# A recurrence and an attention tail: one VectorE operation moved, two GpSimd copies dropped, scores of both groups moved up

**Profiler page.** One profiled execution on the slowest core, in us unless ns is written; L12 is line 12 of the kernel. 1 busy time (PEld: TensorE's weight loads), 2 busy tenths in 40 slices (PEclk: granted clock), 3 DMA queues, 4 the chain that ended last, 5 costly groups with the idle time before them and its releaser, 6 DMA issues.

```text
span 928.3 us, 48570 instructions
## 1 busy us (share of the span) xinstructions
PE 710.6 (77%) x18366; PEld 581.0 (63%) x18366; DVE 785.8 (85%) x5662; ACT 421.7 (45%) x2027; POOL 468.3 (50%) x2177
## 2 busy tenths in 40 slices
PE   3667677788788788787787787787787787787775
PEld 1423232347777777777777777777777777777752
DVE  5567677319999999999999999999999999999964
ACT  2436666634444444444444444444444444444431
POOL 6312222115656666656656665656656656656620
PEclk9669999995555555555555555555555555555568
DMA  8233100000000000000000000000000000000001
GB/s 239 77 100 102 58 6 4 3 0 4 5 4 5 4 4 4 4 4 4 4 4 5 4 5 4 5 4 4 4 5 5 4 4 5 4 5 4 5 2 47
DMA packets 9891, 17.59 MB, mean 19 GB/s; under 512 B 3386, under 2 KB 6264, under 8 KB 9528
## 3 DMA queue, kind: packets, MB, share of 16 engines
q1 hardware_dynamic: 8392, 13.03, 5.0%
q10 hardware_dynamic: 1264, 1.44, 0.5%
HBM read 4.62 MB, written 1.26 MB: 6 GB/s over the span
## 4 chain that ended last, share of the span: by engine, by line
DVE 52%; PE 20%; ACT 16%; issue 6%; DMA 3%; SPq 2%; ACTq 1%; POOL 0%; DVEq 0%; POOLq 0%
PE psum L1018 10%; ACT tst L500 8%; DVE tst L679 6%; DVE tst L683 6%; DVE base L696 5%; DVE cub L688 4%; DVE p L699 4%; DVE gsum L668 4%; DVE u L674 3%; DVE q L702 3%; ACT rz L482 3%; PE psum L1128 3%; DVE lin_dp L709 2%; DVE q_raw L702 2%; PE psum L1191 2%
## 5 line engine op out<-in xcount | busy, mean ns | idle before, releaser
L1018 PE MATMUL psum<-tst,cpl_parts 128*128 128x8 bf16 x12288 | 422.2, 169 | 135.2 <-ACT tst L500 130.3
L1018 PEld LDWEIGHTS psum<-tst,cpl_parts 128*128 128x128 bf16 x12288 | 378.2, 105 | 168.6 <-ACT tst L500 152.1
L1002 PE MATMUL psum<-hst,whh_parts 128*128 128x24 bf16 (+2 forms) x4608 | 158.7, 174 | 8.1 <-DVE hst L664 3.8
L1002 PEld LDWEIGHTS psum<-hst,whh_parts 128*128 128x128 bf16 x4608 | 143.2, 104 | 15.6 <-issue 4.0
L500 ACT ACTIVATE tst<-q 128x16 f32<-128x16 f32 x256 | 55.1, 215 | 170.8 <-DVE q L702 170.8
L873 DVE TENSOR_REDUCE mx<-psum 128x2 f32<-128x512 f32 x128 | 85.4, 686 | 31.3 <-PE psum L1095 30.0
L679 DVE TENSOR_TENSOR tst<-tst 128x16 f32<-128x16 f32 x512 | 88.7, 173 | 27.4 <-ACT tst L500 22.4
L683 DVE TENSOR_TENSOR tst<-tst 128x16 f32<-128x16 f32 x512 | 96.5, 189 | 0.0
L696 DVE SCALAR_TENSOR_TENSOR base<-cub,lin 128x16 f32<-128x16 f32 x512 | 92.5, 181 | 0.0
L373 POOL TENSOR_TENSOR lin_qd<-drive_half,q 128x16 f32<-128x16 f32 x128 | 28.5, 223 | 101.4 <-DVE q L787 101.1
L503 ACT ACTIVATE sq<-q 128x16 f32<-128x16 f32 x384 | 78.4, 204 | 0.0
(11 more groups left out here) (189 smaller groups left out, 1439.2 us busy)
## 6 DMA issues: line engine op xcount, KB each, us to landing
qs<-q_parts SPq DMA_DIRECT2D x48, 64.0 KB, 2.0
ks<-k_parts SPq DMA_DIRECT2D x48, 64.0 KB, 2.0
mask<-in_cond ACTq DMA_DIRECT2D x1, 1024.0 KB, 5.3
xn<-in_x SPq DMA_DIRECT2D x1, 1024.0 KB, 7.4
qs<-fill SPq DMA_DIRECT2D x2, 512.0 KB, 7.8
ks<-fill SPq DMA_DIRECT2D x2, 512.0 KB, 10.6
result<-pt SPq DMA_DIRECT2D x4, 256.0 KB, 2.6
whh<-in_L_cond_W_hh SPq DMA_DIRECT2D x1, 768.0 KB
```

The lines of the kernel that those rows point to most:

```text
L1002: mm = nc.tensor.matmul(gh_ps[:, j, 0:g, :], whh_parts[:, w, k, P * j:P * j + P], h_up[:, 0:g, k, :], start=(w == 0 and k == 0), stop=(w = ...
L1018: mm = nc.tensor.matmul(couple_ps[:, o, :], cpl_parts[:, w, k, P * o:P * o + P], t_up[:, g, k, :], start=(g == 0 and w == 0 and k == 0), s ...
```

**Starting point.**

| what | value |
|---|---|
| time, median of 3 runs (lowest to highest) | 944.16 us (936.57 to 946.71) |
| the profiled execution's own time | 930.13 us |
| its span in the profile | 928.3 us |
| mean granted TensorE clock | 0.608 |
| busy: VectorE / TensorE matmuls / GpSimd / ScalarE | 785.8 / 710.6 / 468.3 / 421.7 us |
| chain that ended last, by engine | VectorE 52%, TensorE 20%, ScalarE 16%, issue 6% |
| one step, from tanh of an evaluation to the same in the next step | 499.83 to 505.14 us |

**Reference program.**

```python
def cell(h, x):                       # layer 1, 128 steps in a row
    gi = x @ W_ih + b_ih
    gh = h @ W_hh + b_hh
    r, z = sigmoid(i_r + h_r), sigmoid(i_z + h_z)
    n = tanh(i_n + r * h_n)
    return (1.0 - z) * n + z * h

def _derivative(q, p, drive, coupling, bias):   # layer 2, four times in each of 128 steps
    dq = q - q ** 3 / 3.0 - p + drive + tanh(q) @ coupling.T + bias
    dp = EPSILON * (q + ALPHA - BETA * p)
    return dq, dp
# _rk4_step: dq1..dq4, then q, p += DT / 6 * (d1 + 2 * d2 + 2 * d3 + d4), clipped to +-20

# layer 3
scores = jnp.einsum('bqd,bkd->bqk', q, k) * sqrt_dk_inv
scores = scores * hmask + (1.0 - hmask) * -1e+30
attn = jax.nn.softmax(scores, axis=2) * vmask
out = jnp.tile(attn @ v, (1, 1, num_header)) @ Wo
```

**Patch.** In the loop, `u` of the fourth evaluation moves on VectorE from ahead of `lin_q4` to behind the third part of tanh, and the wait for `q_mix` now stands ahead of that for q. GpSimd no longer copies a step's gate inputs and x into small tiles (`pool_gru_inputs`); the operations that used the copies read the big tiles. In the last stage TensorE does keys, queries, values and scores of both groups ahead of the first group's transposed scores, VectorE makes both `k3` first, and the scores' banks in PSUM and the waits that guard them are changed to fit.

```diff
@@ GpSimd
-        def pool_gru_inputs(pool, t):
-
-            nc.gpsimd.tensor_copy(gi_n[:], gi[:, t, 4:6, :]).then_inc(gi_n_ready, 1)
-            nc.gpsimd.tensor_copy(x_now[:], xs[:, t, :, :]).then_inc(x_now_ready, 1)
...
-            pool.wait_ge(gi_n_ready, t + 1)
-            nc.gpsimd.tensor_tensor(n_in[:], rhn[:], gi_n[:], ALU.add).then_inc(n_in_ready, 1)
+            nc.gpsimd.tensor_tensor(n_in[:], rhn[:], gi[:, t, 4:6, :], ALU.add).then_inc(n_in_ready, 1)
...
-            pool.wait_ge(x_now_ready, t + 1)
             pool.wait_ge(h_ready, t + 1)
-            nc.gpsimd.tensor_tensor(x2[odd][:], x_now[:], hst[:, 0, :, :], ALU.add).then_inc(x2_ready, 1)
+            nc.gpsimd.tensor_tensor(x2[odd][:], xs[:, t, :, :], hst[:, 0, :, :], ALU.add).then_inc(x2_ready, 1)
@@ VectorE, evaluation four
+            dve.wait_ge(q_mix_ready, i + 1)
             dve.wait_ge(q_ready, n)
-            dve_u(dve, qe[3], pv[3])
-            dve.wait_ge(q_mix_ready, i + 1)
             nc.vector.scalar_tensor_tensor(lin_q4[:], qe[3][:], 1.0 / 3.0, q_mix[:], ALU.mult, ALU.add).then_inc(lin_q4_ready, 1)
...
             dve_lin(dve, STEP[3], pv[3], lin_q4).then_inc(lin_ready, 1)
             dve_t_part3(dve, n)
+            dve_u(dve, qe[3], pv[3])
             dve.wait_ge(lin_ready, i + 1)
@@ the last stage
-        t3_bank, s3_bank, st3_bank = bank[4:8], bank[2:6] + [bank[0], bank[6], bank[0], bank[6]], bank[2:6]
+        t3_bank, s3_bank = bank[4:8], bank[2:6] + [bank[0], bank[6], bank[2], bank[3]]
+        st3_bank = [bank[4], bank[5], bank[0], bank[6], bank[2], bank[3], bank[4], bank[5]]
...
             dve_k3(0)
+            dve_k3(1)
             for g in range(4):
                 dve_max3(g)
             dve_nm3(0)
-            dve_k3(1)
...
                 if q and first == 2:
-                    pe.wait_ge(mx3_ready, b)
+                    pe.wait_ge(mx3_ready, 2)
...
-                if q:
-                    pe.wait_ge(pt3_ready, b - 2)
+                if (q, first) == (0, 2):
+                    pe.wait_ge(mx3_ready, 6)
+                if (q, first) == (1, 2):
+                    pe.wait_ge(pt3_ready, 2)
...
-                if q == 0:
-                    pe.wait_ge(mx3_ready, 7)
-                else:
-                    pe.wait_ge(mx3_ready, 8)
...
-            keys3(0)
-            queries3(0)
-            values3(0)
+            for q in range(2):
+                keys3(q)
+                queries3(q)
+                values3(q)
             scores3(0)
             scores3(2)
-            keys3(1)
-            queries3(1)
-            values3(1)
+            scores3(4)
+            scores3(6)
             queries3_again(0)
+            queries3_again(1)
             max_rows3(0)
             scores3_t(0)
             scores3_t(2)
-            scores3(4)
-            scores3(6)
-            queries3_again(1)
             max_rows3(1)
             scores3_t(4)
             scores3_t(6)
```

More of the change, by code:

```diff
@@ L133, in build @@
         z_new = sb("z_new", [P, HALF, B])
-        gi_n = sb("gi_n", [P, HALF, B])
-        x_now = sb("x_now", [P, HALF, B])
         x2 = [sb(f"x2_{k}", [P, HALF, B]) for k in range(2)]
@@ L225, in build @@
             sem("h_rest_ready"), sem("h_part3_ready"), sem("gh_ready"), sem("gi_slot_ready"), sem("gsum_ready"))
-        rz_ready, rhn_ready, gi_n_ready, n_in_ready, n_ready = (
-            sem("rz_ready"), sem("rhn_ready"), sem("gi_n_ready"), sem("n_in_ready"), sem("n_ready"))
+        rz_ready, rhn_ready, n_in_ready, n_ready = (
+            sem("rz_ready"), sem("rhn_ready"), sem("n_in_ready"), sem("n_ready"))
         z_not_ready, zh_ready, z_new_ready, h_ready = sem("z_not_ready"), sem("zh_ready"), sem("z_new_ready"), sem("h_ready")
-        x_now_ready, x2_ready, drive_ready, drive_half_ready, drive_sixth_ready = (
-            sem("x_now_ready"), sem("x2_ready"), sem("drive_ready"), sem("drive_half_ready"), sem("drive_sixth_ready"))
+        x2_ready, drive_ready, drive_half_ready, drive_sixth_ready = (
+            sem("x2_ready"), sem("drive_ready"), sem("drive_half_ready"), sem("drive_sixth_ready"))
         q_ready, t_ready, t_rest_ready, t_part3_ready, sq_ready, cub_ready, base_ready, couple_ready = (
@@ L384, in pool_rk @@
             if more:
-                pool_gru_inputs(pool, i + 1)
                 pool_gru_gates(pool, i + 1)
@@ L466, in _ @@
             pool.wait_ge(ones_filled, 1)
-            pool_gru_inputs(pool, 0)
             pool_gru_gates(pool, 0)
@@ L639, in act_pt3 @@
                 act.wait_ge(st3_ready, b + 1)
-                nc.scalar.activation(pt3[:, b, :], st3_bank[b % 4], ACT.Exp).then_inc(pt3_ready, 1)
+                nc.scalar.activation(pt3[:, b, :], st3_bank[b], ACT.Exp).then_inc(pt3_ready, 1)
             act.wait_ge(consts3_ready, 1)
@@ L1271, in scores3_t @@
                     pe.wait_ge(q3m_ready, q + 1)
-                if q:
-                    pe.wait_ge(pt3_ready, b - 2)
+                if (q, first) == (0, 2):
+                    pe.wait_ge(mx3_ready, 6)
+                if (q, first) == (1, 2):
+                    pe.wait_ge(pt3_ready, 2)
                 for t in range(2):
                     for g in (first, first + 1):
-                        mm = nc.tensor.matmul(st3_bank[g][:, D * t:D * t + D], k3[rows_of(g), q, P * t:P * t + P],
+                        mm = nc.tensor.matmul(st3_bank[4 * q + g][:, D * t:D * t + D], k3[rows_of(g), q, P * t:P * t + P],
                                               q3m[rows_of(g), q, :], start=True, stop=True)
```

**Forecast.** The prediction took VectorE as busiest in the 128 steps, but waiting for TensorE at each evaluation's end. It counted 6 us from the loop and 2 to 2.5 from the last stage, sum 8 us: 936 us, 80% range 929 to 944.

**Effect.** Run time stayed within half a per cent, down by 0.46%.

Timed side by side, the changed kernel took 933.93 us and the kernel before 936.64 us (medians of 20 runs each); the ratio is 0.9954, with a 95% interval of 0.9932 to 0.9976. By the ratio the change is worth 4.3 us of 936.64, between 2.2 and 6.4; 8 us were forecast. The medians are over all runs; the ratio leaves disturbed ones out, such as one of 2286.25 us of the changed kernel.

What follows compares the result with a forecast made beforehand.

Steps and rivals of the forecast that it cites:

- evaluation four loses 0.06 us per step: Loop, evaluation four: first matmul to q_raw takes 0.90 us against 0.84 in the others, as tanh's second part starts late.
- this shortens the loop by 6 us: Loop, 128 steps: both edits together recover most of 0.06 us a step, at best 7.7 us; 6 counted.
- u behind the third part gains little by itself: Loop, evaluation four: moving u frees 0.07 to 0.09 us, but the rest of h still needs GpSimd's h.
- The forecast's way to a slower time: Loop: moved u pushes base, third part of h and p_raw past the last matmul; 0.1 us a step, about 955 us; 0.06.
- the copies' worth is indirect: Loop, GpSimd's idle time: without the copies gsum, rz and h come up to 0.1 us earlier, so tanh's second part can follow.
- the last stage gives 2 to 2.5 us: Last stage: first group starts about 1 us later, but sums come near 910 instead of 912.45, gaining 2 to 2.5 us.

**Why the prediction was right on the range and wrong on the loop.**

Some terms first. Each of the 128 steps has four evaluations, and each of these ends when VectorE writes q (`q_raw` in the fourth) from the sum of TensorE's 24 coupling matmuls. h is the GRU's state: GpSimd makes it, and VectorE then makes its "rest" and its "third part", the second and third of the three bf16 parts that the GRU's matmuls use.

The main cause: the gain comes from the last stage alone, and the loop's two edits cancel. In the last stage the second group's scores no longer stand behind the first group's transposed scores, and the softmax's sums start 18.4 us behind the loop's end in place of 20.2. With the last stage's change alone the kernel took 0.9943 of the time before (0.9911 to 0.9976); with the loop's change alone 1.0001 (0.9969 to 1.0034). Inside the loop, moving u cost about what dropping GpSimd's copies won: without the copies and with u in its old place the loop took 671.2 us, with both edits 679.1, with u moved and the copies kept 684.4, and 678.8 with neither (one profile each; profiles of the same loop differ by up to 1.8 us).

**That evaluation four loses 0.06 us per step, and that the change gives it back: right.** The interval from q of evaluation three to `q_raw` fell from a median of 1.39 to 1.33 us, 6.8 us over the loop.

**That this shortens the loop by 6 us: wrong; this is the step that failed.** The forecast took each evaluation as closed at its end by TensorE's matmuls and looked for what stood ahead of them in evaluation four alone. Between evaluation four and evaluation one TensorE also does half of a GRU step, 18 matmuls that take 0.62 us together, and these need the third part of h. In six of the seven profiles (the seventh leaves that operation out) the GRU's weight loads start 0.27 to 0.32 us behind the start of that operation in every step, 0.28 in the median, whatever else was changed. The operation itself started 1.08 us behind q of evaluation three before and 1.10 with the change: the second part of tanh came 0.06 us earlier, but u now stands between it and the third part of h and took 0.10 us. So the matmuls of evaluation four finished earlier, the weight loader then stood idle for 0.17 us in place of 0.09, and evaluation one grew from 1.32 to 1.38 us: 6.9 us over the loop, all of the gain. With the third part of h left out, evaluation one was back at 1.31 us; the loop took 675.8 us, as evaluation four rose to 1.36.

**That u behind the third part gains little by itself, because the rest of h waits for GpSimd: right about the wait, too kind about the price.** With u moved and the copies kept, the rest of h still started 0.03 us behind the end of GpSimd's h, evaluation four stayed at 1.38 us, and evaluation one went to 1.38: the loop was 5.6 us longer. The forecast's way to a slower time named this, with u pushing the third part of h back, and gave slower by over 1% a chance of 0.06; what it pushed was not `q_raw` but the next evaluation.

**That the copies' worth is indirect: right in kind, but their removal was worth most without the move of u and was counted only as a help to it.** They stood in GpSimd's idle time, and VectorE paid for them. In evaluation two of the kernel before:

```profile
504.27 0.19 POOL L341 COPY gi_n<-ks 128x16 f32<-128x16 f32 x1
504.28 0.22 DVE L683 TENSOR_TENSOR tst<-tst 128x16 f32<-128x16 f32 x1
504.41 0.19 POOL L342 COPY x_now<-xs 128x16 f32<-128x16 f32 x1
504.42 0.21 DVE L696 SCALAR_TENSOR_TENSOR base<-cub,lin 128x16 f32<-128x16 f32 x1
504.55 0.35 DVE L668 TENSOR_REDUCE gsum<-psum 128x48 f32<-128x192 f32 x1
```

The third part of tanh took 0.216 us on the mean beside the copies and 0.175 in the changed kernel, and `base` 0.206 and 0.170. Behind them on VectorE stands the GRU's sum, `gsum`, from which ScalarE and GpSimd make the gates and h: it started 0.94 us behind q of evaluation one before, 0.90 in the changed kernel, and 0.87 with no copies and u in its old place. GpSimd's h started 0.20, 0.16 and 0.09 us behind q of evaluation three. With u in its old place that was enough for both ends: the third part of h at 1.01 us, the loop 7.6 us shorter. The Trainium skill, "SBUF — State Buffer", section "Who interferes with whom", says that a VectorE instruction with two inputs in SBUF contends with a GpSimd instruction that reads SBUF. The trace agrees: the slow operations are such ones. The Trainium skill, same page, section "Summary: rules for kernel authors", adds that the later of the two is blocked until the first ends. With this the trace does not agree: the third part of tanh began 0.01 us behind a copy of 0.19 us (504.28 and 504.27) and took 0.22 us, so it lost about 0.05 us and not the copy's time.

**That the last stage gives 2 to 2.5 us: the right term, at the low end of what was measured.** Alone it was worth 5.3 us by the ratio, between 2.2 and 8.3. The forecast had the first group start about 1 us later and the sums 2.4 us earlier; the first group's transposed scores started 13.7 us behind the last `q_raw` in place of 11.8, 1.9 later, and the sums 1.8 us earlier. From the last `q_raw` to the end, five profiles with the new order took 34.4 to 35.4 us and two with the old one 36.1 and 40.0. The sums start 17.7 to 18.5 us behind the last `q_raw` in those five, against 20.2 and 21.9 in the two with the old order. Of the 1.8 us between the profiles of before and after, the order is the cause; a detail missed in it is that TensorE does both groups' second queries ahead of the first group's maxima, so that these start 0.60 us behind the end of the operation they wait for (907.28 plus 0.17, to 908.05) and not 0.06 as before. What the ratio shows beyond that may be clock: in the slower of the two old profiles the granted clock fell to 0.61 and 0.55 where the other had 1.00. How often the old order falls to the low clock there was not tried, so the split between order and clock stays open.

The sum was therefore 8 us forecast, 4.3 us measured (2.2 to 6.4): 0 in place of 6 from the loop, and 4 or so in place of 2 from the last stage. The time itself, 933.93 us, lies in the forecast's range of 929 to 944, and only 2 us from the forecast's 936. That closeness is luck: the gain was about half of the forecast one, and the kernel before, timed again, took 936.64 us and not the 944.16 from which the forecast started.

**What to carry to other kernels.**

Where a loop passes from engine to engine, follow every hand-over to the end of the loop: an operation moved behind one that is waited for also moves ahead of others, and here the one that suffered was read by the next engine's next block. Price two edits that stand in one change apart as well as together; here the one that looked like a help was worth 7.6 us of the loop by itself, and the one that looked like the point cost 5.6 us by itself. An operation in the idle time of one engine may still be paid for by another that runs beside it; here the profile showed this as 0.04 us in the mean of each of two operations of the other.

**What the hardware showed that was not expected.**

- How long a VectorE operation of 16 elements per partition takes depends on when a GpSimd operation begins. In the loop of the kernel before, of the operations with two inputs and none that the profile calls psum, 409 had no GpSimd operation beside them and took 0.167 us on the mean, at most 0.177. Another 878 began within 0.06 us after a GpSimd operation began: 0.205 us on the mean, and 690 of them 0.20 or more. The other 2,773, also beside GpSimd but at other moments, took 0.172 us, and only one of them 0.20 or more. Dropping two copies of about 0.19 us in GpSimd's idle time brought the loop's step from 5.32 to 5.25 us in the median.
- Taking out the operation between two others did not bring the second one forward: `p_raw`, which waits for `base`, came 0.19 us behind it with the third part of h between, and 0.26 us without, where two waits stand directly in front of it. No run here tells why.
- In the last stage the same instructions had a granted clock of 1.00 in one execution and 0.55 in another, that is, at or near the lower level of 1.2 GHz for most of that stretch; the second group's transposed scores took 1.16 and 2.11 us.
